# Preparing batch 0 for its first head group alone, with the rest beside the first maximum pass

### What is the reference?

```python
x = x + tanh(g_xattn[0]) * xattn(layernorm(x), ctx, ctx, mask, Wq, bq, Wk, bk, Wv, bv, Wo, bo)
x = x + tanh(g_ffn[0])  * ffn(layernorm(x), w1, b1, w2, b2)

def xattn(query, key, value, mask, ...):        # B=4, S=512, SK=1601, D=256, 16 heads
    Q, K, V = heads(query @ Wq + bq), heads(key @ Wk + bk), heads(value @ Wv + bv)
    energy = einsum('bhqd,bhkd->bhqk', Q, K) / sqrt(16)
    energy = where(mask[:, None] == 0, -1e9, energy)      # mask is int32, (4, 512, 1601)
    return merge(softmax(energy) @ V) @ Wo + bo
```

### What does the change do?

Batch 0's list now holds only the lower keys and the query of the lower head half ("k", "q" with index 0), and only group 0's rows of them are stored at first, each block of keys to a semaphore of its own and then loaded into the stack at once (`load_near`). The upper half's keys and query, the mask's row and the values are done between the chunks of the first maximum pass. Their three-part split moves from VectorE and ScalarE to GpSimd. Group 1's rows are stored after group 0's loads, and the stacks of groups 1, 2 and 3 are loaded as their parts are stored. The stack areas are cleared by GpSimd alone, written as f32 words. Masks 0, 1, 4, 5, 6 and 7 of batch 0 are loaded from ScalarE's queue at the start, 4 to 7 into the buffer of batch 1's bias, and masks 2 and 3 from GpSimd's queue; all four context blocks and x are loaded at the start. The mask's row of stack 0 is loaded after the first maximum pass. Declarations and changes of names are left out here.

```diff
@@ -44,6 +44,7 @@
 MC = QT * HG * NCH
 
 HALF = CW * 2
+FIRST_MASKS = (0, 1, 4, 5, 6, 7, 2, 3)
...
@@ -92,7 +93,7 @@
         jobs = []
         for kb in blocks:
             jobs += [("cT", 0, kb), ("cT", 1, kb), ("k", 0, kb)]
-        jobs += [("xT", 0, 0), ("xT", 1, 0), ("q", 0, 0)] + [("k", 1, kb) for kb in blocks] + [("q", 1, 0)] + masks
+        jobs += [("xT", 0, 0), ("xT", 1, 0), ("q", 0, 0)] + masks + [("k", 1, kb) for kb in blocks] + [("q", 1, 0)]
...
@@ -181,25 +182,18 @@
 def first_plan():
 
     steps, todo = [], pieces(0)
-    mask_at = {("k", 0, 0): 0, ("k", 0, 1): 2, ("k", 0, 2): 4, ("k", 0, 3): 6}
-    tail = [s for s in todo if JOBS[0][s[2]][0] == "v"]
-    for step in todo:
-        if step in tail:
-            continue
-        kind, i, kb = JOBS[0][step[2]]
-        if (kind, i, kb) == ("xT", 0, 0):
-            steps.extend([("LN", 0), ("XN", 0)])
+    rest = todo.index(("J", 0, job(0, "sum", 0), 0))
+    after = {("k", 0, 2): [("LN", 0)], ("k", 0, 3): [("XN", 0), ("M", 0, 0), ("M", 0, 1)],
+             ("q", 0, 0): [("F",)] + [("M", 0, n) for n in FIRST_MASKS[2:]]}
+    for step in todo[:rest]:
         steps.append(step)
-        if (kind, i, kb) in mask_at and step[3] == DC - 1:
-            n = mask_at[(kind, i, kb)]
-            steps.extend([("M", 0, n), ("M", 0, n + 1)])
-    steps.append(("F",))
-    steps.append(("L0",))
+        if step[3] == matmul_pieces(*JOBS[0][step[2]]) - 1:
+            steps.extend(after.get(JOBS[0][step[2]], []))
+    beside = todo[rest:]
     for m in range(MC):
         steps.append(("C", 0, m))
-        if m % 4 == 3 and tail:
-            steps.append(tail.pop(0))
-    steps.extend(tail)
+        while beside and m >= 2 and (len(todo) - rest - len(beside)) * (MC - 8) < (m - 1) * (len(todo) - rest):
+            steps.append(beside.pop(0))
     steps.append(("T", 0))
     return steps
...
     for _j, (_kind, _i, _kb) in enumerate(JOBS[_b]):
-        by = BY_ACT if _kind in ("cT", "xT", "row", "w") or (_kind in ("k", "q") and _b) else BY_DVE
+        by = BY_ACT if _kind in ("cT", "xT", "row", "w") or (_kind in ("k", "q") and (_b, _i) != (0, 0)) else BY_DVE
         by[(_b, _j)] = len(by)
 SPLITS = [[j for j, x in enumerate(JOBS[b]) if x[0] in ("k", "q")] for b in range(B)]
+FIRST = [j for j in SPLITS[0] if JOBS[0][j][1] == 0]
+BY_POOL = {(b, j): n for n, (b, j) in enumerate((b, j) for b in range(B) for j in SPLITS[b] if not (b == 0 and j in FIRST))}
+K_ROWS = ((0, 16, 0), (32, 64, DH), (64, 96, 0), (96, 112, 0))
+Q_ROWS = ((0, 16, 0), (32, 48, 0), (48, 64, 0), (64, 80, DH), (80, 96, DH), (96, 112, 2 * DH))
+ONES = 1.0 + 16256 / 2 ** 23
...
@@ -341,14 +351,18 @@
                 def load_block(b, kb):
                     k0, kn = KEY_BLOCKS[kb]
                     slot = kb % 2
-                    if kb >= 2:
+                    if b == 0 and kb >= 2:
+                        dst, done = c0, c_first[slot]
+                    else:
+                        dst, done = c_s, c_in[slot]
+                    if b and kb >= 2:
                         sp.wait_ge(job_filled, filled(b, "cT", DC - 1, kb - 2))
                     elif b:
-                        sp.wait_ge(job_filled, filled(b - 1, "cT", DC - 1, kb + 2))
+                        sp.wait_ge(job_filled, filled(b - 1, "cT", DC - 1, kb + 2 if b > 1 else kb))
                     if kn == 512:
-                        sp.dma_start(c_s[:, slot, :, :], ctx_in[b, k0:k0 + kn, :].rearrange("(t p) d -> p t d", p=P)).then_inc(c_in[slot], 16)
+                        sp.dma_start(dst[:, slot, :, :], ctx_in[b, k0:k0 + kn, :].rearrange("(t p) d -> p t d", p=P)).then_inc(done, 16)
                     else:
-                        sp.dma_start(c_s[0:kn, slot, 0, :], ctx_in[b, k0:k0 + kn, :]).then_inc(c_in[slot], 16)
+                        sp.dma_start(dst[0:kn, slot, 0, :], ctx_in[b, k0:k0 + kn, :]).then_inc(done, 16)
...
-                        sp.wait_ge(bias_ready, b * len(M_PIECES) + n - 1)
+                    sp.wait_ge(bias_ready, b * len(M_PIECES) + n - 1)
                     sp.dma_start(m_s[:, n % 2, 0:cn], mask[b, qt * P:(qt + 1) * P, c0:c0 + cn]).then_inc(m_in[n % 2], 16)
 
-                def store_parts(b, j):
+                def store_parts(b, j, groups):
                     kind, m, kb = JOBS[b][j]
                     src = parts_of(b, j)
                     k0, kn = KEY_BLOCKS[kb] if kind == "k" else (0, S)
-                    if b == 0:
-                        sp.wait_ge(lo_ready, SPLITS[0].index(j) + 1)
-                        out = first_out[m]
+                    if (b, j) in BY_POOL:
+                        sp.wait_ge(split_ready, BY_POOL[(b, j)] + 1)
                     else:
-                        sp.wait_ge(split_ready, splits_before(b, j) + 1)
-                        out = parts_out[splits_before(b, j) % 2]
-                    for g in (2 * m, 2 * m + 1):
+                        sp.wait_ge(lo_ready, FIRST.index(j) + 1)
+                    for g in groups:
+                        if b:
+                            out = parts_out[splits_before(b, j) % 2]
+                        else:
+                            out = first_out[m] if g else near_out[FIRST.index(j)]
                         rows = slice(GR * (g % 2), GR * (g % 2) + GR)
                         dram = (kparts_d if kind == "k" else qparts_d)[b * NG + g, :, :, :, :]
                         for part in range(PARTS):
                             sp.dma_start(dram[part, :, :, k0:k0 + kn].rearrange("d h c -> h d c"), src[rows, part, 0:kn]).then_inc(out, 16)
 
+                def load_near(n):
+
+                    kind, m, kb = JOBS[0][FIRST[n]]
+                    k0, kn = KEY_BLOCKS[kb] if kind == "k" else (0, S)
+                    stack, dram, where = (kst[0], kparts_d, K_ROWS) if kind == "k" else (qst[0], qparts_d, Q_ROWS)
+                    src = dram[0, :, :, :, :].rearrange("a d h c -> (a d) h c")
+                    sp.wait_ge(near_out[n], PARTS * 16)
+                    sp.wait_ge(stack_ready[0], 4)
+                    for r0, r1, s0 in where:
+                        sp.dma_start(stack[r0:r1, :, k0:k0 + kn], src[s0:s0 + r1 - r0, :, k0:k0 + kn]).then_inc(stack_in[0], 16)
...
 
                 def after_job(b, j):
                     kind, i, kb = JOBS[b][j]
-                    if kind in ("k", "q"):
-                        store_parts(b, j)
+                    if kind in ("k", "q") and (b, j) in BY_POOL:
+                        store_parts(b, j, (2 * i, 2 * i + 1))
+                        if b == 0 and kind == "q":
+                            load_stack(0, 2)
+                            load_stack(0, 3)
+                    elif kind in ("k", "q"):
+                        store_parts(0, j, (0,))
+                        if FIRST.index(j):
+                            load_near(FIRST.index(j) - 1)
+                        if kind == "q":
+                            load_near(FIRST.index(j))
+                            for a in FIRST:
+                                store_parts(0, a, (1,))
                     if kind == "cT" and i == DC - 1:
-                        if kb + 2 < len(KEY_BLOCKS):
+                        if b == 0 and kb < 2:
+                            load_block(1, kb)
+                        elif b and kb + 2 < len(KEY_BLOCKS):
                             load_block(b, kb + 2)
-                        elif b + 1 < B:
+                        elif b and b + 1 < B:
                             load_block(b + 1, kb - 2)
                     if (kind, i) == ("xT", DC - 1) and b + 1 < B:
                         load_x(b + 1)
                     if kind == "row":
                         sp.wait_ge(job_act, BY_ACT[(b, j)] + 1)
                         sp.dma_start(maskrow_d[b, :].rearrange("(t p) -> t p", p=P), rowsb[:, :]).then_inc(row_out, 16)
+                        if b == 0:
...
                 sp.dma_start(wk_s[:, :, :], wk.rearrange("(c p) d -> p c d", p=P)).then_inc(k_weights_in, 16)
                 sp.dma_start(bk_s[:, :], bk.rearrange("(c p) -> p c", p=P), allow_slow_non_contiguous=True).then_inc(k_weights_in, 16)
-                load_block(0, 1)
-                for n in (0, 1):
-                    load_mask(0, n)
+                for kb in (1, 2, 3):
+                    load_block(0, kb)
...
                     elif kind == "M":
                         b, n = step[1:]
-                        if n + 2 < len(M_PIECES):
+                        if b == 0 and n in FIRST_MASKS[-2:]:
+                            load_mask(1, n - FIRST_MASKS[-2])
+                        elif b and n + 2 < len(M_PIECES):
                             load_mask(b, n + 2)
-                        elif b + 1 < B:
+                        elif b and b + 1 < B:
                             load_mask(b + 1, n + 2 - len(M_PIECES))
-                    elif kind == "L0":
-                        for g in range(NG):
-                            load_stack(0, g)
...
```

(157 more changed lines are left out.)

14 lines of the change are left out of this document (6 added, 8 removed).

### Where does the old version spend its time?

How to read it: one execution, slowest core, us unless ns; L and a number is a source line. 1 busy time by engine, 2 the same in 40 slices (tenths; PEclk the granted TensorE clock), 3 DMA queues, 4 the chain that set the end, 5 groups by cost and what they waited for, 6 DMA issues and landing times. The chain is left out here.

```text
span 1111.9 us, 16045 instructions
## 1 busy us (share of the span) xinstructions
PE 882.7 (79%) x4883; PEld 365.6 (33%) x4960; DVE 748.7 (67%) x2513; ACT 562.8 (51%) x1048; POOL 246.3 (22%) x307
## 2 busy tenths in 40 slices
PE   3232377899999699999989989999888988058797
PEld 1111133344323234333224434323223221044556
DVE  7422296786788477678876767888678840059884
ACT  1102004456667455667655566666576778004651
POOL 9200005314500044432004441400001000421000
PEclk8556598999999899999999999999899999588999
DMA  4233961321174342115615200370601000520001
GB/s 138 68 103 109 152 100 50 103 77 49 54 128 70 61 132 76 55 46 120 108 38 134 68 24 20 88 139 2 165 1 23 11 2 11 143 96 0 20 19 39
DMA packets 49533, 78.95 MB, mean 71 GB/s; under 512 B 12700, under 2 KB 38304, under 8 KB 47904
## 3 DMA queue, kind: packets, MB, share of 16 engines
q1 hardware_dynamic: 43424, 69.09, 27.0%
q0 software_dynamic: 2368, 6.43, 1.7%
q10 hardware_dynamic: 3648, 2.30, 0.8%
HBM read 58.04 MB, written 19.55 MB: 70 GB/s over the span
## 5 line engine op out<-in xcount | busy, mean ns | idle before, releaser
L672 DVE CUSTOM_DVE_ANT_0 junk<-ps,bias 128x401 bf16<-128x401 f32 (+1 forms) x1024 | 534.5, 573 | 188.9 <-PE ps L926 185.2
L637 ACT ACTIVATE probs<-ps 128x512 f32<-128x512 f32 (+1 forms) x832 | 445.0, 602 | 265.1 <-PE ps L948 200.7
L926 PE MATMUL ps<-kst,qst 112*128 112x401 bf16 (+1 forms) x1024 | 346.5, 345 | 72.4 <-DMA kst<-maskrow_d 34.4
L948 PE MATMUL ps<-qst,kst 128*128 128x512 bf16 (+1 forms) x759 | 289.6, 388 | 26.4 <-ACT probs L637 12.2
L965 PE MATMUL ps<-probs,vals 128*32 128x512 f32 (+1 forms) x1664 | 224.5, 612 | 0.1
L926 PEld LDWEIGHTS ps<-kst,qst 112*128 112x128 bf16 x1024 | 100.7, 99 | 339.5 <-DVE cmax L672 246.1
L948 PEld LDWEIGHTS ps<-qst,kst 128*128 128x128 bf16 (+1 forms) x832 | 83.1, 101 | 138.8 <-ACT probs L637 68.1
L672 DVE DVE_READ_ACCUMULATOR2_ANT cmax<- 128x1 f32 x1024 | 84.9, 83 | 0.0
L532 POOL TENSOR_SCALAR negmax<-negmax 128x16 f32<-128x16 f32 x16 | 4.5, 279 | 322.7 <-DVE negmax L680 322.6
L514 POOL TENSOR_SCALAR kp<-kf 128x512 bf16<-128x512 f32 (+1 forms) x30 | 39.6, 1322 | 138.7 <-ACT kf L612 138.7
L525 POOL DMA_DIRECT2D heads_d<-outs x16 | 10.2, 635 | 215.8 <-DVE outs L687 215.8
(11 more groups left out here) (127 smaller groups left out, 734.5 us busy)
## 6 DMA issues: line engine op xcount, KB each, us to landing
kst<-kparts_d SPq DMA_DIRECT2D x32, 400.2 KB
kparts_d<-kp SPq DMA_DIRECT2D x108, 64.0 KB
m_s<-in_mask_BxSxS_ik_dram SPq DMA_DIRECT2D x16, 401.0 KB, 4.6
kst<-kparts_d SPq DMA_DIRECT2D x32, 200.1 KB
m_s<-in_mask_BxSxS_ik_dram SPq DMA_DIRECT2D x16, 399.5 KB, 5.1
c_s<-in_ctx_dram SPq DMA_DIRECT2D x12, 512.0 KB, 4.0
qst<-qparts_d SPq DMA_DIRECT2D x96, 64.0 KB
heads_d<-outs POOLq DMA_DIRECT2D x16, 256.0 KB, 2.5
```

The lines of the kernel that those rows point to most:

```text
L637: nc.scalar.activation(probs[0:r, tile % PR, h, :], ps[0:r, BANK_S + n % RING_S, :], ACT.Exp, scale=SCALE).then_inc(exps, 1)
L672: nc.vector.tensor_tensor_reduce(junk[:, n % RING_C, 0:cn], ps[:, BANK_C + n % RING_C, 0:cn], bias[:, b % 2, qt, c0:c0 + cn], 1.0, LOWEST, ...
L926: nc.tensor.matmul(ps[:, BANK_C + n % RING_C, 0:cn], qst[g][0:MAX_ROW, h, qt * P:(qt + 1) * P], kst[g][0:MAX_ROW, h, c0:c0 + cn], start=Tr ...
L948: last = nc.tensor.matmul(ps[0:r, bank, :], kst[g][:, h, kt * P:kt * P + r], qst[g][:, h, :], start=True, stop=not mixed)
```

### How long did it take before?

| | before |
|---|---|
| median of three executions, us | 1110.88 |
| profiled execution, us (its span) | 1113.65 (1111.9) |
| TensorE matmul busy, us (share) | 882.7 (79%) |
| VectorE busy | 748.7 (67%) |
| ScalarE busy | 562.8 (51%) |
| GpSimd busy | 246.3 (22%) |
| mean granted TensorE clock | 0.91 |
| TensorE idle before the first maximum pass, us | 34.4 |

### What happened to the run time?

Change in run time: -5.2%.

The kernel took 1055.12 us in the median of four executions (1051.21 to 1058.76), against 1111.95 us before (four executions, 1110.07 to 1116.86). The ratio is 0.948, with a 95% interval of 0.944 to 0.953: 57 us less.

A forecast was written before the change was run, and what follows sets the result against it. The prediction saw no engine as the bound at the start, only waits for chains of steps. Scores starting 71 us earlier took 1111 to 1040; 3 us for transfers still under way gave 1043 us, range 1030 to 1062.

The forecast's parts named there:

- No engine is the bound at the start: In the stretch where the change acts, the kernel waits for chains of steps, which the change takes apart.
- The first maximum pass starts near 51 us: Batch 0's first chunk of scores for the maxima was to start near 51 us, 77 us earlier.
- the key blocks' end near 22 us: At the start, key blocks were to follow one another to about 22 us, x and the query to about 38.
- The inputs and group 0's transfers need nearly the same time: Before the first pass, about 6 MB of inputs and group 0's 2.4 MB were to need nearly the chain's time.
- its 131 GB/s: Rate used for the start's transfers: what the DMA engines moved between 101 and 138 us in the kernel before.
- The query's store, its landing, ten issues and their landing take 10 to 12 us: Between the query, at about 38 us, and the first maximum pass, these steps were to add some 10 to 12 us.
- The pass gets 5 to 8 us longer by the upper half's work beside it: First maximum pass: upper keys' 6.61 us of matmuls, the query, the mask's row and waits charged at 5 to 8 together.
- The first score comes 71 us earlier, and later steps keep their length: After the first maximum pass, scores were to start near 104 us, 71 earlier; everything later was to keep its length.
- The slower way, 1118 us,: Upper groups' splits on GpSimd, stores and TensorE's in-order waits delay first scores 75 us more than counted; chance of slower 0.02.
- The sum: Whole kernel: 1111 less 71 gives 1040, plus 3 us, predicted 1043 us, range 1030 to 1062.
- the forecast's own start at 1040: Whole kernel: 1111 us less the 71 us by which scores start earlier, before 3 us were added.
- the 3 us held in reserve: Added to the total of 1040 us for stores and stack loads still under way.

### Why was the prediction right, and where it was off?

The main cause of the measured 57 us is that the first chunk of the first maximum pass no longer waits until the parts of all four head groups have been split, stored and queued ahead of the first stack's loads. With that order put back (and the upper half's work ahead of the pass) the kernel took 1086.14 us, against 1051.53 us with only the work ahead: 34.6 us. Up to 8.4 us of that are waits of the stores for GpSimd's splits of the upper half, which are slower than those of the kernel before. The masks come second: with masks 2 to 7 back in the ring that SyncE refills behind its stores, the kernel took 1070.47 us, 15.4 us more than the 1055.12 of the change. That is their price in the new order; in the kernel before, VectorE stood 24.5 us in three waits for masks (8.11, 8.41 and 7.93 us) before it could normalise x. The clearing comes third: VectorE clearing two of the four stacks again cost 8.7 us (1063.84), and moving the clearing alone on the kernel before gave 13.5 us (1099.03 against 1112.57). These terms, 34.6, 15.4 and 8.7, come to 59 us; they are differences of medians of kernels that spread by up to 13 us, so the closeness to 57 is partly luck.

- **No engine is the bound at the start; the gain is a chain made shorter.** The prediction said so, and it held: TensorE's busy time is 882.7 us before and 875.2 after, and the first chunk came at 59.05 us instead of 128.61, 69.6 us earlier.
- **The first maximum pass starts near 51 us.** It started at 59.05, and this is the step that failed first. The prediction put the key blocks' end near 22 us and the query's near 38; VectorE's splits of the first three blocks ended at 34.5, and the query's at 45.55. One reason is the start: the first key matmul began at 12.39 us (7.54 before), after a wait for a bias of 1 KB, which landed 10.5 us after its issue instead of 3.9, when masks and all context blocks were loaded at once. Another is an operation of VectorE on 128x4 values:

```profile
25.59 5.58 POOL L575 MEMSET kst<- 32x3202 f32 x2
...
28.49 2.71 DVE L892 TENSOR_SCALAR rstd<-mean_var 128x4 f32<-128x4 f32 x1
...
31.23 0.21 ACT L745 ACTIVATE rstd<-rstd 128x4 f32<-128x4 f32 x1 [4.53 <-DVE rstd L892]
```

  These rows are of the timeline after. The same operation took 0.17 us before; here it ended (31.20) as GpSimd's clearing did (31.17), and ScalarE's square root and everything in order behind it stood for that. The second reason is worth 2.5 us: with VectorE clearing two of the stacks again, GpSimd was done at 17.9 us, the same operation took 0.17 us, and from its end to the end of the query's last split that kernel and the changed one both took 14.35 us. What an earlier start alone would bring was not tried. With the masks back in SyncE's ring the first split was 3.65 us earlier and the first chunk still at 59.27: normalising x took 4.75 us beside GpSimd's clearing instead of 1.38, and two mask issues stood among SyncE's issues for the stack.
- **The inputs and group 0's transfers need nearly the same time.** By the prediction's own figures they do not: 6 and 2.4 MB at its 131 GB/s are 64 us, 13 more than the 51 it starts the pass at. It did no harm, because the DMA engines moved 7.98 MB in the first 40 us, 199 GB/s.
- **The query's store, its landing, ten issues and their landing take 10 to 12 us.** From the end of the query's last split (45.55) to the first chunk they took 13.5 us. SyncE's own row of issues fills most of that: the last key block's store and loads stand in it too, so the query's store was issued only at 49.54, and four stack loads by block took 2.50 us to issue.
- **The pass gets 5 to 8 us longer by the upper half's work beside it.** It got 3.4 us longer. And putting the work beside the pass buys nothing: with it ahead of the pass the kernel took 1051.53 us (1046.12 to 1058.86), no more than the change's 1055.12, because TensorE otherwise stands idle for 16.5 us just there.
- **The first score comes 71 us earlier, and later steps keep their length.** It came 58.4 us earlier. The sum had a term at nothing: the rows of the first maxima, 4 KB each, now share the DMA engines with the loads of stacks 2 and 3 (a busy share of 0.93 between 102 and 117 us) and landed 8.3 us after their issue in the median of the three, against 2.5 us before, so the way from last maximum to first score took 14.65 us and not 6.93. The prediction had put 3 us at the end for transfers still under way. That these loads are the cause is shown by holding them until the rows had landed: the way fell to 8.40 us. But the kernel still took 1055.07 us, since batch 1's masks then came late. The later steps did keep their length: 937.0 us before and 932.9 after.
- **The slower way, 1118 us,** by splits and stores of the upper groups holding the first scores back, did not come. The splits on GpSimd ended at 95.96 us, before the last maximum at 101.83.
- **The sum.** Forecast 1043, measured 1055.12: inside the range of 1030 to 1062. From the forecast's own start at 1040, without the 3 us held in reserve, a first chunk 8 us late, a way of the maxima 7.7 us longer and a pass growing by 3.4 instead of 6.5 us lead to 1052.6; the rest is within the spread of the executions.

### What carries over to other kernels?

Where a first stage has nothing to hide behind, look at what its first consumer needs and put everything else behind that in the issuing queue: here the order of the stores and loads was worth 34.6 us, the clearing 9 to 14, and moving the matmuls of the upper half out of the way nothing, because their engine was waiting anyway. Loading everything at once has a price: the one small word-sized load that the chain starts with gets slower. And a transfer taken off one wait lands on another, so read which one comes next before holding it back.

### What did the runs show of the hardware that was not expected?

- **GpSimd's clearing holds VectorE's tensor_scalar operations.** Beside GpSimd's memsets a mask conversion went from 0.53 us to about 3.1 us (6.20 us for two) in the run with the clearing alone moved, the 128x4 operation from 0.17 to 2.71 us in the changed kernel, and the four operations that normalise x from 1.38 to 4.75 us in the run with the masks back in the ring, while the splits that read PSUM kept their 0.75 us. The Trainium skill, page "SBUF — State Buffer", section "Who interferes with whom", says that VectorE's copy and tensor_scalar forms in a two-port mode and GpSimd take one shared pair of ports as a lock for a whole instruction, and that the one that starts second blocks fully. The trace agrees: the 128x4 operation began at 28.49 us, just after a memset, and ended 0.03 us after that memset's end.
- **A small load takes longer beside large ones of another queue.** The 1 KB bias, issued by SyncE at the same time in all kernels (1.8 us), landed after 10.5 us when ScalarE's queue had four mask loads under way, after 6.2 us when it had only the two smaller ones of them, and after 3.9 us in the kernel before. The maxima's rows, issued by ScalarE, landed after 8.3 us beside SyncE's stack loads, after 2.7 us with those held back, and after 2.5 us before. The Trainium skill, page "DMA: Bandwidth & Descriptors", section "Issuing engines are not separate DMA queues", says that all issuers' transfers end on the same 16 DMA engines and interleave there. The trace agrees, with these numbers.
